# Stacking q and k through DRAM, and maxima on sixteen rows, in a seven-step attention pipeline

**Trace summary.** How to read it: one execution, slowest core, us unless ns; L and a number is a source line. 1 busy time by engine, 2 the same in 40 slices (tenths; PEclk the granted TensorE clock), 3 DMA queues, 4 the chain that set the end, 5 groups by cost and what they waited for, 6 DMA issues and landing times.

```text
span 912.6 us, 20511 instructions
## 1 busy us (share of the span) xinstructions
PE 796.4 (87%) x5830; PEld 613.4 (67%) x5831; DVE 540.6 (59%) x1575; ACT 435.2 (48%) x800; POOL 389.7 (43%) x421
## 2 busy tenths in 40 slices
PE   3799998988989999999863089999999999999995
PEld 2567666666666766666532078888888888888884
DVE  5677887988999988989779422223232223232231
ACT  2476765767766767767582032222232322232321
POOL 3222243444443444444236424454454444454552
PEclk9899999999999999999975589999999999999998
DMA  4014245011111011111106013233233223233332
GB/s 167 22 61 135 76 129 151 26 48 48 58 58 58 24 58 36 57 58 35 37 24 207 7 33 56 47 53 52 46 49 54 47 47 57 46 50 54 46 52 30
DMA packets 59355, 54.86 MB, mean 60 GB/s; under 512 B 17232, under 2 KB 52816, under 8 KB 59312
## 3 DMA queue, kind: packets, MB, share of 16 engines
q1 hardware_dynamic: 43344, 35.62, 12.8%
q0 software_dynamic: 15680, 18.69, 12.6%
q10 hardware_dynamic: 288, 0.00, 0.0%
HBM read 35.73 MB, written 18.29 MB: 59 GB/s over the span
## 4 chain that ended last, share of the span: by engine, by line
PE 56%; DVE 17%; issue 14%; POOL 5%; DMA 4%; ACT 3%; DVEq 1%; POOLq 0%; SPq 0%; ACTq 0%
PE bank L1389 22%; PE bank L1399 13%; DVE maxes L974 4%; PE bank L1207 4%; PE bank L1185 3%; PE bank L1408 3%; PE bank L1192 3%; PE bank L1222 2%; PE bank L1251 2%; POOL expert_rows L563 2%; DMA work<-max_t 2%; PE bank L1375 2%; DVE work L1046 2%; POOL work L529 1%; ACT work L647 1%
## 5 line engine op out<-in xcount | busy, mean ns | idle before, releaser
L587 POOL DMA_INDIRECT out_rows<-y_sb,row_info x71 | 112.4, 1583 | 182.5 <-DVE y_sb L1143 177.2
L690 ACT ACTIVATE work<-bank 128x512 f32<-128x512 f32 x256 | 149.8, 594 | 78.9 <-PE bank L1251 74.8
L974 DVE TENSOR_REDUCE maxes<-bank 128x2 f32<-128x512 f32 x256 | 171.7, 682 | 23.7 <-PE bank L1222 21.0
L1136 DVE TENSOR_TENSOR hid<-silu,bank 128x512 f32<-128x512 f32 x71 | 48.8, 688 | 202.6 <-PE bank L1389 202.6
L1399 PE MATMUL bank<-w_dn,hid_t 128*128 x568 | 134.4, 380 | 0.8 <-ACT hid_t L757 0.8
L1389 PE MATMUL bank<-hi,rows_hi 128*128 x284 | 118.8, 418 | 6.1 <-issue 5.1
L1222 PE MATMUL bank<-work 96*128 96x256 bf16 x512 | 100.2, 278 | 17.7 <-DVE maxes L974 15.9
L1389 PE MATMUL bank<-hi,rows_lo 128*128 x284 | 112.7, 397 | 0.0
L1251 PE MATMUL bank<-work 98*128 98x256 bf16 x512 | 102.3, 283 | 11.2 <-DMA work<-max_t 7.3
L1389 PE MATMUL bank<-w_lo,rows_hi 128*128 x284 | 111.3, 392 | 0.0
L1399 PEld LDWEIGHTS bank<-w_dn,hid_t 128*128 128x128 f32 x568 | 102.5, 190 | 11.9 <-issue 1.0
(11 more groups left out here) (143 smaller groups left out, 1231.2 us busy)
## 6 DMA issues: line engine op xcount, KB each, us to landing
work<-in_x SPq DMA_DIRECT2D x32, 256.0 KB, 2.9
work<-in_ctx_t SPq DMA_DIRECT2D x16, 256.0 KB, 3.0
w_gu<-in_w_gate SPq DMA_DIRECT2D x4, 1024.0 KB, 6.5
w_gu<-in_w_up SPq DMA_DIRECT2D x4, 1024.0 KB, 9.8
out_rows<-work SPq DMA_DIRECT2D x16, 256.0 KB, 2.2
normed_rows<-work SPq DMA_DIRECT2D x16, 256.0 KB, 2.2
w_dn<-in_w_down SPq DMA_DIRECT2D x4, 1024.0 KB, 9.5
row_info<-expert_rows SPq DMA_DIRECT2D x71, 1.0 KB, 1.7
```

The costliest lines, as they stand in the source:

```text
L587: nc.gpsimd.indirect_dma_start(out=out[:, :], out_offset=bass.IndirectOffsetOnAxis(ap=row_info[w][:, 0:1].bitcast(U32), axis=0), in_=y_sb[ ...
L690: nc.scalar.activation(probs[h % NPROB], st_bank[h % 2][:, :], ACT.Exp, scale=float(HD) ** -0.5).then_inc(exp_done, 1)
L974: nc.vector.tensor_reduce(maxes[:, v // 8, (v // 4) % 2, 2 * (v % 4):2 * (v % 4) + 2], s_bank[v % 2][:, :].rearrange("p (h s) -> p h s", h ...
```

**Starting point.**

| | value |
|---|---|
| time, median of 3 runs | 923.06 us |
| span of the profiled execution | 912.6 us |
| PE busy | 796.4 us, 87% |
| DVE busy | 540.6 us, 59% |
| ACT busy | 435.2 us, 48% |
| POOL busy | 389.7 us, 43% |
| DMA | 54.86 MB, mean 60 GB/s |
| 120 to 380 us: ACT casts of the split, lines 630, 637 and 638 | 35.5 us |
| 120 to 380 us: ACT copies of the transposed maxima, line 665, x19 | 6.5 us |
| 120 to 380 us: ACT normalisation of 128x256, line 673 | 591 ns each |
| 240 to 275 us, chain that ended last: DMA of the maxima | 13.4% |

**Computes.**

```python
def attention(q, k, v, Wq, bq, Wk, bk, Wv, bv):      # 16 heads of 16 features
    qp = einsum('bsd,ed->bse', q, Wq) + bq           # q = layernorm(x); k = v = ctx_1024
    kp = einsum('bsd,ed->bse', k, Wk) + bk
    vp = einsum('bsd,ed->bse', v, Wv) + bv
    # each reshaped to (B, H, S, 16)
    score = einsum('bhqd,bhkd->bhqk', qp, kp) / sqrt(16)
    out = einsum('bhqk,bhkd->bhqd', softmax(score), vp)
    return out                                       # reshaped back to (B, S, 256)

x = x + tanh(g_xattn) * attention(layernorm(x), ctx_1024, ctx_1024, ...)
x = x + tanh(g_ffn) * top_2_of_8_experts(layernorm(x), ...)
```

**Change tried.** q and k are now projected with features on the partitions, from weights whose columns ACT permutes once, so that partition d*8+h of chunk c holds feature d of head 2h+c. ACT adds the bias and casts the first part straight from PSUM, DVE makes the residue, ACT casts the second part, POOL subtracts for the third. The three parts are written by DMA to a DRAM tensor of 96 rows (a first part to three of the six slots, a second to two, a third to one) and read back by DMA, 96 partitions with 8 heads each, in two halves. The transposes and their copies out of PSUM, the replicating copies and the separate bias addition are gone.

The maxima of eight heads, in two parts, are put by a TensorE product with the identity on rows 96 to 111, and ACT copies them under four heads at a time, broadcast. A constant of -1 in the two rows of its own head, and 0 in the others, stands against them on the other side; the contraction is 112 rows where it was 98. The second normalisation moves from DVE to ACT, and the stages are spread over seven steps (lead +4, prep +3, near +2, nxt +1, step, post -1, late -2, route -3) where there were five; the list of steps has 23 where it had 20.

```diff
+        stacked = [[nc.dram_tensor(f"stacked_{'qk'[t]}{k}", [KROWS, H * S], BF16, kind="Internal").ap()
+                    for t in range(2)] for k in range(2)]
...
-            for c in range(-2, FIRST):
+            for c in range(-4, FIRST):
...
-            for c in range(LAST + 1, B + 2):
+            for c in range(LAST + 1, B + 3):
... # SyncE
-            def max_rows(el, half):
+            def spread_out(el, t):
...
+                sp.wait_ge(part3, el.count(2, 2 - t))
+                rows = stacked[k][t].rearrange("(r d) (h s) -> (d h) r s", r=SLOTS, h=H // CHUNK)
+                for r0, n, of in (((0, 3, 0), (3, 2, 1), (5, 1, 2)), ((0, 3, None), (3, 2, None), (5, 1, None)))[t]:
+                    source = (parts[:, t, 0:n, :] if of is None else
+                              parts[:, t, of:of + 1, :].to_broadcast([P, n, CHUNK * S]))
+                    sp.dma_start(rows[:, r0:r0 + n, :], source).then_inc(split_out[t][k], 16)
+            def stacked_in(el, half):
...
+                heads = slice(HALF * half, HALF * (half + 1))
+                for t, to in enumerate((q_st, k_st)):
+                    sp.dma_start(to[k][0:KROWS, heads, :],
+                                 stacked[k][t].rearrange("r (h s) -> r h s", h=H)[:, heads, :]
+                                 ).then_inc(qk_in[half][k], 16)
... # GpSimd: residue() is gone, third() is one operation
+                    nc.gpsimd.tensor_tensor(parts[:, j, 2, :], rest[j], parts[:, j, 1, :], ALU.subtract
+                                            ).then_inc(part3, 1)
... # ScalarE
+            for t in range(2):
+                for dt in range(DT):
+                    for c in range(CHUNK):
+                        nc.scalar.copy(
+                            w_qk[t][:, dt, c, :].rearrange("p (d h) -> p d h", d=HD),
+                            w_raw[t][:, dt, :].rearrange("p (h c d) -> p c d h", c=CHUNK, d=HD)[:, c, :, :]
+                        ).then_inc(qk_w_ready, 1)
...
+                    for c in range(CHUNK):
+                        nc.scalar.activation(parts[:, j, 0, c * S:(c + 1) * S], (bank_a, bank_b)[j][:, c * S:(c + 1) * S],
+                                             ACT.Identity, bias=bqk[:, j, c:c + 1]).then_inc(part1, 1)
...
+                    nc.scalar.copy(parts[:, j, 1, :], rest[j]).then_inc(part2, 1)
-                def stack_out(n):
...
-                    nc.scalar.copy(max_t[half][:, :], bank_c[:, :].bitcast(BF16)[0:MROWS * HALF, 0:S]
+                    nc.scalar.copy(q_st[el.turn()][KROWS:KROWS + MAXROWS, 4 * n:4 * (n + 1), :],
+                                   bank_c[KROWS:KROWS + MAXROWS, 0:S].unsqueeze(1).to_broadcast([MAXROWS, 4, S])
                                    ).then_inc(max_t_sb, 1)
... # VectorE: replicate(), project_out() and stack_out() are gone
+                def project_rest(j):
...
+                    for c in range(CHUNK):
+                        nc.vector.scalar_tensor_tensor(
+                            out=rest[j][:, c * S:(c + 1) * S], in0=(bank_a, bank_b)[j][:, c * S:(c + 1) * S],
+                            scalar=bqk[:, j, c:c + 1], in1=parts[:, j, 0, c * S:(c + 1) * S],
+                            op0=ALU.add, op1=ALU.subtract).then_inc(rest_ready, 1)
... # TensorE: stack() is gone
+                def project_heads(t, c, of, to):
+                    for dt in range(DT):
+                        i = nc.tensor.matmul(to[:, c * S:(c + 1) * S], w_qk[t][:, dt, c, :], of[:, dt, :],
+                                             start=dt == 0, stop=dt == DT - 1)
...
-                        i = nc.tensor.transpose(
-                            to[:, :].bitcast(BF16)[0:MROWS * HALF, j * P:(j + 1) * P],
-                            max_parts[half][:, j, :, :].rearrange("p m h -> p (m h)"), ident_b[:, :])
+                        i = nc.tensor.matmul(bank_c[KROWS:KROWS + MAXROWS, j * P:(j + 1) * P],
+                                             max_parts[half][:, j, :, :].rearrange("p m h -> p (m h)"), ident_b[:, :],
+                                             start=True, stop=True, tile_position=(0, KROWS))
...
-                                                 k_st[k][0:KROWS + MROWS, h, kt * P:(kt + 1) * P],
-                                                 q_st[k][0:KROWS + MROWS, h, :], start=True, stop=True)
+                                                 k_st[k][0:KROWS + MAXROWS, h, kt * P:(kt + 1) * P],
+                                                 q_st[k][0:KROWS + MAXROWS, h, :], start=True, stop=True)
```

More of the change, by code:

```diff
@@ L43 @@
 QT = S // P
-PARTS = 6
-KROWS = PARTS * HD
+SLOTS = 6
+SPLIT = 3
+KROWS = SLOTS * HD
+CHUNK = 2
 MROWS = 2
+MAXROWS = MROWS * H // 2
 STRIP = 32
@@ L364, in load, with load_ctx_k @@
+            def load_ctx_k(el):
+                if el.after_first(QT, 0):
+                    sp.wait_ge(proj_ps, el.count(QT, 0))
                     sp.sem_inc(sp_went_on, 1)
[L365 to L373, removed]
+                sp.dma_start(ctx_k, ctx_t[:, el.rows()].rearrange("(t p) s -> p t s", p=P)).then_inc(ctx_k_in, 16)
@@ new lines, in load_ctx_v @@
+            def load_ctx_v(el):
+                if el.after_first(QT, 0):
+                    sp.wait_ge(v_ps, el.count(QT, 0))
+                    sp.sem_inc(sp_went_on, 1)
+                sp.dma_start(ctx_v, ctx_t[:, el.rows()].rearrange("(t p) s -> p t s", p=P)).then_inc(ctx_v_in, 16)
+            load_x(Step(0, 0))
+            sp.dma_start(w_raw[0], wq_t.rearrange("(t p) n -> p t n", p=P)).then_inc(qk_w_in, 16)
+            sp.dma_start(w_raw[1], wk_t.rearrange("(t p) n -> p t n", p=P)).then_inc(qk_w_in, 16)
@@ L397, in one @@
-            def one(step):
-                prep, nxt, post = step.to(2), step.to(1), step.to(-1)
-                if prep.live() and step.c >= 0:
-                    load(prep)
+                if el.second():
+                    for half in range(2):
+                        sp.wait_ge(qk_in[half][k], el.to(-2).landed(32))
+                    sp.sem_inc(sp_went_on, 1)
+                sp.wait_ge(part3, el.count(2, 2 - t))
+                sp.sem_inc(sp_went_on, 1)
+                rows = stacked[k][t].rearrange("(r d) (h s) -> (d h) r s", r=SLOTS, h=H // CHUNK)
@@ L401, in one @@
+            def one(step):
+                ahead, lead, prep, near, nxt, post, late = (step.to(5), step.to(4), step.to(3), step.to(2), step.to(1),
+                                                            step.to(-1), step.to(-2))
+                if nxt.live():
+                    stacked_in(nxt, 1)
+                if ahead.live() and ahead.c >= 2:
+                    load_x(ahead)
+                if lead.live() and lead.c >= 1:
+                    load_ctx_k(lead)
                 if step.live():
@@ L406, in one @@
                     sp.dma_start(xres[k], token_tiles(x_rows, step)).then_inc(xres_in[k], 16)
[L407 to L415, removed]
+                if late.live():
+                    k = late.turn()
+                    sp.wait_ge(xn_ready, late.count(QT, QT))
+                    sp.sem_inc(sp_went_on, 1)
+                    sp.dma_start(token_tiles(normed, late), xn[k]).then_inc(xn_out[k], 16)
+                if prep.live():
+                    spread_out(prep, 1)
+                if near.live():
+                    stacked_in(near, 0)
+                if near.live() and near.c >= 1:
+                    load_ctx_v(near)
+                if prep.live():
+                    spread_out(prep, 0)
                 if post.live():
@@ L683, in one @@
                         leading_bits((h - 3) // 2)
-                    if nxt.live() and h < 4:
-                        stack_out(h)
                     if step.live():
@@ L691, in one @@
                                              scale=float(HD) ** -0.5).then_inc(exp_done, 1)
-                    if post.live() and h == 3:
+                    if route.live() and h == 1:
+                        act.wait_ge(route_in, route.count(2, 1))
+                        nc.scalar.activation(ex[:, :, :], lg[:, :, :], ACT.Exp).then_inc(route_exp, 1)
+                    if prep.live() and h == 2:
+                        first_part(1)
+                    if step.live() and h in (3, 4):
+                        max_out(step, h - 1)
@@ L706, in one @@
[L706 to L713 removed]
+                    if prep.live() and h == 5:
+                        first_part(0)
@@ new lines, in one @@
+                    if prep.live() and h == 6:
+                        second_part(1)
+                    if late.live() and h in (6, 7):
+                        if h == 6:
+                            act.wait_ge(rstd2_ready, late.count(1, 1))
+                            if late.second():
+                                act.wait_ge(xn_out[late.turn()], late.to(-2).landed())
+                                act.wait_ge(xn_t_ps, late.count(1, -1))
+                        norm_apply(h - 6, rstd2, shift2, x1[late.turn()], xn[late.turn()], xn_ready)
```

(108 more changed lines are left out.)

508 lines of the change are left out of this document (164 added, 344 removed).

**Forecast.** PE and DVE together were taken to bound the attention stage, at 27.4 us an element, falling to 22.4. 923 - 80 + 20 (filling 15, draining 5) = 863 us, 8 times in 10 between 838 and 898.

**After the run.** Change in run time: -3.1%.

The changed kernel took 893.28 us in the median of four runs (887.29 to 897.93), the kernel before 922.82 us beside it. The ratio is 0.9685, 95% interval 0.9626 to 0.9745: faster by 3.1%, or 29.5 us.

The account below looks back on a forecast made before the run.

Parts of the forecast that it names:

- the period of a step: Attention stage, one batch element: falls from 27.4 to 22.4 us, 5.0 us in each of 16 elements, 80 us off.
- the drain: End of the attention pipeline: the longer draining after added steps gives back 5 us.
- The work of the engines: Attention stage, busy time an element: PE falls from 24.9 to 19.9 us, DVE from 24.5 to 18.8, ACT stays at 19.
- The residues on DVE: Attention stage: DVE gains four residues of 256 columns an element, 1.4 us at least, about 1.9.
- every hand-over gets a slot or more of slack: Between attention stages: added slack, so three balanced engines with two-deep banks keep 12% over the busiest, 22.4 us.
- the terms of the sum: Whole kernel: 923 us before, 80 off in the attention elements, 20 given back by filling and draining, 863 us.
- surcharge: Attention period above the busiest engine's time: 10% before, 12% forecast after the change.
- The traffic: DMA an element: 3.1 MB new beside 1.6 MB; 4.7 MB at 305 GB/s need 15.5 us of 22.4, below the period.
- The rival that was named: Attention DMA: 1 KB writes and reads at half rate hold the period at 27.4 us, about 943 us; no own chance given.
- What filling gives back: Chain into the first element: weight permutation on ACT (eight copies) and a DRAM write and read cost 15 us.

**Why the prediction was right and wrong.**

The forecast was 863 us and the result 893.28, in the range of 838 to 898 but with half of the gain (29.5 us of 60). The side was right; the size of the gain was wrong in one main term, the period of a step, and in one small one, the drain.

**The work of the engines: nearly right, and short by 1.1 us on the busiest.** It was forecast that PE, DVE and ACT would fall to or stay at 19.9, 18.8 and 19 us an element; they are busy 21.0, 19.6 and 19.6 (24.9, 24.5 and 19.0 before). The 64 transposes and their copies are gone, and the longer maxima copies fill ScalarE again: 16x1024 takes 1005 ns, as 96x1024 did with 1007. The residues on DVE, forecast at 1.9 us an element, are four of 475 ns. Of PE's 1.1 us about half stands in long steps: with nearly the same instructions PE was busy 20.4 us in a step of 22.6 us at a granted clock of 1.00, and 24.0 in one of 26.8 at 0.87.

**The period: the step that failed.** It was forecast as the busiest engine plus 12%, 22.4 us, with the words that every hand-over gets a slot or more of slack. Measured: 24.0 us over 15.94 steps (27.2 before), so 50.5 us came from the stretch instead of 80. In the terms of the sum, 24.0 is 14% above the busiest engine's 21.0: of the 1.6 us that were missed, 1.2 are PE's longer busy time with its surcharge, and the rest the larger surcharge. What the sum left out is waiting for the new reads, which it put at nothing because their bytes fit. Two loops set the steps, neither of which an average over engines shows. In the first, ScalarE's four maxima copies of 1.0 us stand in two bunches, one ahead of the copy of the heads which PE needs before the next value products: 22.7 us of waits of PE. In the second, SyncE holds the reads of the low half of stacked q and k behind a store that waits for ScalarE's normalisation (52.0 us in ten waits) and behind the writes of k; in two steps followed in the trace the reads land 8.3 and 6.2 us after their issue, and the next step's scores start 0.12 us behind the landing. The main cause is these two loops together: with seven eighths of the reads left out and the maxima copied under one head of four, the time went from 889.0 to 853.4 us and the period to 21.8 us on the same chip. With all work kept, but the low-half reads put ahead of the store and the writes and the copy of the heads ahead of the maxima copies, the time fell by 21.2 us to 867.8 us. How the loss divides between the two loops stays open: each cut alone was run on another chip, where the changed kernel was not, and gave 0.8% (reads) and 1.5% (copies) by ratio to the kernel before, or 15.0 and 22.6 us if the changed kernel takes 889 us there too. When only the copies were narrowed, PE's waits for stacked k rose from 8.7 to 13.9 us. When the low-half reads no longer held PE, by the cut or by being moved ahead, four or more steps in a row took 22.5 or 22.6 us, so the forecast of 22.4 was close to the pace of the engines alone, and the mean of 24.0 lies above it by steps of up to 26.9. Part of these is a cause outside both loops, read from traces and not tested: reads of the high half stand directly behind a 1024 KB load of the experts' weights, and landed after 15.4 and 14.6 us in two steps of the change. That cutting work did more than reordering it leaves part of the loss to ScalarE's sum (82% busy) and to the traffic, and these runs don't divide it further.

The Trainium skill, "DMA: Bandwidth & Descriptors", section "Anatomy of one DMA — SWDGE (gpsimd) path", says that the DMA engines don't wait on semaphores, and that a transfer's wait is taken on the issuing sequencer, before the transfer is dispatched. The trace agrees on SyncE's queue: the reads stood behind the 52.0 us of waits of another transfer for the normalisation. Put ahead of it in the program, they were issued 11 to 14 us after the first exponential of a step instead of 15 to 20, and then waited for their own buffer.

**The traffic: fitted by rate, missed by time.** It was forecast that 4.7 MB an element need 15.5 us at 305 GB/s and so stay below the period. They are 5.1 MB (ctx is now loaded twice, which is 0.26 MB of it) and the rings are busy 0.85 of 23.9 us, 20.3 us, which scales to 252 GB/s. That still is below the period, but a load of x now lands after 7.3 us instead of 2.9, and the landing of the reads sits in the loop. The rival that was named, the period held at 27.4 by slow transfers, did not come.

**What filling gives back: 15 us forecast, 14.4 measured, in part by luck.** The forecast put it on the permutation of the weights and the way through DRAM; about 5 us of it was again the place of the reads in SyncE's queue, which it didn't name (on one chip the first exponential came at 55.1 us with the reads put ahead, and the copy of the heads with them, and at 60.3 in the changed kernel).

**What draining gives back: 5 us forecast, 12.1 measured.** The last heads are gated 16.7 us after the last exponential began; before the change it was 9.7. These 7.0 us are most of the 12.1, and where the other 5.1 lie was not looked into. The timeline of the kernel after (start us, us, engine, line, what, idle before):

```profile
446.64 2.28 DVE L347 TENSOR_TENSOR w_lo<-w_gu,hi 128x2048 fp32r<-128x2048 f32 x1
...
448.94 4.49 POOL L347 TENSOR_TENSOR w_lo<-w_gu,hi 128x2048 fp32r<-128x2048 f32 x1
449.12 4.34 DVE L975 CAST slots<-slot_f 128x4 uint32<-128x4 f32 x1
...
453.72 2.28 DVE L347 TENSOR_TENSOR w_lo<-w_gu,hi 128x2048 fp32r<-128x2048 f32 x1
...
456.32 0.21 ACT L718 ACTIVATE ex<-lg 128x16 f32<-128x16 f32 x1 [11.67 <-DVE lg L890]
456.44 0.57 ACT L682 COPY work<-bank 128x512 f32<-128x512 f32 x1
...
457.06 1.97 PE L1305 MATMUL bank<-ident,work 128*128 128x128 f32 x8 [9.61 <-ACT work L682]
...
460.70 0.48 DVE L867 SCALAR_TENSOR_TENSOR work<-bank,tanh_g,den 128x256 f32<-128x256 f32 x1
```

and the kernel before at the same place:

```profile
480.12 0.60 ACT L690 ACTIVATE work<-bank 128x512 f32<-128x512 f32 x1 [1.43 <-PE bank L1251]
...
482.76 0.58 ACT L657 COPY work<-bank 128x512 f32<-128x512 f32 x1 [1.95 <-PE bank L1207]
...
483.40 1.97 PE L1281 MATMUL bank<-ident,work 128*128 128x128 f32 x8 [0.70 <-ACT work L657]
...
489.81 0.48 DVE L845 SCALAR_TENSOR_TENSOR work<-bank,tanh_g,den 128x256 f32<-128x256 f32 x1
```

Before, the copy of the heads followed the exponential after 2 us of wait for PE. Now it stands behind a routing exponential that waits 11.67 us for DVE, and DVE has two splits of expert weights (2.28 us each) in front and a cast of four numbers that lasts 4.34 us while GpSimd splits weights for 4.49. PE idles 9.61 us. The Trainium skill, "SBUF — State Buffer", section "SBUF: two separate sides", says that a GpSimd instruction and a VectorE instruction in a two-port mode (or with two SBUF inputs, against a GpSimd instruction that reads SBUF) share a pair of ports under an exclusive lock, so that the one that comes second is held for the other's whole instruction. The trace agrees in time: the cast began 0.18 us after GpSimd's split, ended 0.03 us after it and lasted 4.34 us, where the same cast took 0.17 us at 466.50 us. In which mode the cast ran, no run here shows. No run changed the drain, so this cause is read from two traces and not tested.

**What to carry to other kernels.**

When work is moved from a bounding engine to DMA, don't ask only whether the bytes fit into the period: follow one step from the first instruction that a landing releases, through the engine and the issuing queue, back to that landing, and put each transfer in the queue where its own data are ready, not behind a store that waits for something else or (by the traces, not tested) behind a large load that nothing needs yet. When several engines are left equally busy, the place of the long operations within a step counts as well as their sum: here two reorderings with all work kept gave 21.2 us of 889. Look at the steps one by one, too, since a mean can hide a few long ones. When edits are to be compared with the changed kernel, run it beside them on the same chip. In the drain of a pipeline, look at what stands ahead of the last result in each engine's order.

**What the runs showed of the hardware.**

- A ScalarE copy of 16x1024 out of PSUM (256 columns read four times over, fp32 to bf16) took 1005 ns and one of 96x1024 (bf16) took 1007 ns: here fewer partitions saved nothing.
- With writes to DRAM, reads back and loads mixed, a DMA share of 0.85 came with 214 GB/s (252 GB/s scaled to a full share); before the change a share of 0.19 came with 58 GB/s (305 scaled). Reads of 384 KB landed after 5.6 and 6.8 us in the median, and after up to 15.4 us where they were issued 1 to 3 us behind a load of 1024 KB.
- The same kernel before took 910.35 us on one chip and 922.99 on another. The experts took 385.3 us on the chip with 910.35 (seven eighths of the reads left out) and 384.8 on the one with 922.99 (the changed kernel again), so by these rows the difference does not lie in them; where it lies was not looked into.
